# Attention scaled in PSUM, output residuals on VectorE instead of GpSimd, the last item's gates read first

**Profiler page.** How to read it: one execution, slowest core, us unless ns; L and a number is a source line. 1 busy time by engine, 2 the same in 40 slices (tenths; PEclk the granted TensorE clock), 3 DMA queues, 4 the chain that set the end, 5 groups by cost and what they waited for, 6 DMA issues and landing times.

```text
span 84.1 us, 1628 instructions; the slowest of 8 cores (82.1 to 84.1 us)
## 1 busy us (share of the span) xinstructions
PE 74.5 (89%) x581; PEld 61.1 (73%) x581; DVE 54.4 (65%) x157; ACT 57.8 (69%) x170; POOL 29.8 (36%) x62
## 2 busy tenths in 40 slices
PE   2979999999979779999999999999999969999800
PEld 1313648767746457789899999999999959999700
DVE  2019994787899989554465665676666656765670
ACT  2401348488999977669689959776977768877730
POOL 5005148972999753640005230000000489000040
PEclk9999999999999999999999999999999999999996
DMA  0889893000000000000000000000000002200001
GB/s 0 182 234 252 249 279 155 8 0 0 0 4 4 0 8 0 0 0 0 0 0 0 0 0 8 0 0 0 4 0 8 0 0 94 94 0 0 0 28 35
DMA packets 1885, 3.45 MB, mean 41 GB/s; under 512 B 339, under 2 KB 1494, under 8 KB 1750
## 3 DMA queue, kind: packets, MB, share of 16 engines
q1 hardware_dynamic: 1590, 3.03, 12.8%
q10 hardware_dynamic: 288, 0.33, 1.8%
HBM read 2.84 MB, written 0.52 MB: 40 GB/s over the span
## 4 chain that ended last, share of the span: by engine, by line
PE 58%; DVE 18%; ACT 11%; DMA 6%; issue 3%; POOL 1%; POOLq 0%
PE ps L687 12%; PE ps L755 10%; DMA X<-x_in 6%; PE ps L767 4%; PE ps L619 3%; ACT tanh_c L471 3%; PE ps L653 3%; ACT xn L489 3%; PE ps L701 3%; PE ps L700 3%; PE ps L706 3%; DVE rmin L894 3%; PE ps L599 2%; DVE cell L983 2%; ACT gate_i L465 2%
## 5 line engine op out<-in xcount | busy, mean ns | idle before, releaser
L687 PE MATMUL ps<-H,W_lstm 128*128 128x128 f32 (+2 forms) x116 | 18.3, 301 | 0.8 <-DVE H L991 0.8
L687 PEld LDWEIGHTS ps<-H,W_lstm 128*128 128x128 f32 x116 | 15.9, 191 | 1.5 <-DVE H L991 1.0
L755 PE MATMUL ps<-h,W_lstm 128*128 128x128 f32 (+2 forms) x96 | 15.4, 304 | 0.0
L755 PEld LDWEIGHTS ps<-h,W_lstm 128*128 128x128 f32 x96 | 13.5, 191 | 0.3
L471 ACT ACTIVATE tanh_c<-cell 128x256 f32<-128x256 f32 (+2 forms) x22 | 7.9, 360 | 6.8 <-DVE cell L983 4.2
L398 POOL TENSOR_SCALAR prob<-H 128x128 f32<-128x128 f32 x7 | 2.3, 324 | 25.4 <-DVE H L991 25.4
L767 PE MATMUL ps<-warm_bf 128*128 128x512 bf16 x23 | 8.2, 515 | 2.1 <-DVE ones L1004 1.6
L465 ACT ACTIVATE gate_i<-ps,half_bias 128x256 f32<-128x256 f32 (+2 forms) x22 | 9.0, 408 | 1.5 <-PE ps L755 1.3
L465 ACT ACTIVATE gate_o<-ps,half_bias 128x256 f32<-128x256 f32 (+2 forms) x22 | 9.3, 424 | 0.0
L465 ACT ACTIVATE gate_g<-ps,bias 128x256 f32<-128x256 f32 (+2 forms) x22 | 9.0, 411 | 0.0
L321 POOL TENSOR_TENSOR rstd<-veps,minus_half 128x2 f32<-128x2 f32 x8 | 5.7, 713 | 8.0 <-DVE veps L870 7.8
(11 more groups left out here) (112 smaller groups left out, 157.4 us busy)
## 6 DMA issues: line engine op xcount, KB each, us to landing
W_lstm<-WihT_in SPq DMA_DIRECT2D x1, 1024.0 KB, 8.1
W_lstm<-WhhT_in SPq DMA_DIRECT2D x1, 768.0 KB, 9.9
out<-prob SPq DMA_DIRECT2D x2, 192.0 KB, 1.9
X<-x_in SPq DMA_DIRECT2D x1, 256.0 KB, 6.1
wqkv<-W_qkv_in ACTq DMA_DIRECT2D x1, 192.0 KB, 5.9
X<-x_in ACTq DMA_DIRECT2D x1, 128.0 KB, 5.5
X<-x_in SPq DMA_DIRECT2D x1, 128.0 KB, 5.3
adj_both<-adj_in SPq DMA_DIRECT2D x1, 128.0 KB, 5.6
```

Source lines behind the costliest of these rows:

```text
L687: l = mm(as_tokens(gate_sums_of(it, gate), it), W_lstm[:, 0, it.p - 1, gate * P:(gate + 1) * P], tokens(it), start=True, stop=it.first)
L755: mm(gate_sums_of(it, gate), W_lstm[:, 1, it.p - 1, gate * P:(gate + 1) * P], before(h2, it), start=False, stop=True).then_inc(gate_sums, 1)
```

**Old kernel.**

| what | value |
|---|---|
| median of 3 runs | 85.64 us |
| the profiled execution: its time | 85.93 us |
| its span (slowest core; the 8 cores 82.1 to 84.1) | 84.1 us |
| granted TensorE clock of the 8 cores | 0.985 to 1.000 |
| busy: PE, ACT, DVE, POOL | 74.5, 57.8, 54.4, 29.8 us |
| chain of waits, by engine | PE 58%, DVE 18%, ACT 11%, DMA 6%, issue 3%, POOL 1% |
| stores of 192 KB, 64 KB: issue to landing | 1.9, 1.6 us |
| VectorE idle before the state at 72.70 us and at 77.75 us (waits for tanh) | 0.38, 0.65 us |
| GpSimd's output residuals | 66.15 to 71.66 us, 79.92 to 80.85 us |

**Reference program.**

```python
h = jnp.maximum(_layernorm(x), 0.0)
x = x + masked_attention(h, W, adj)          # 4 heads of 32
h = jnp.maximum(_layernorm(x), 0.0)
h1 = relu(einsum('ts,bsh->bth', adj, h @ Wg0 + bg0))
h  = relu(einsum('ts,bsh->bth', adj, h1 @ Wg1 + bg1))
for p in range(1, 5):
    nw = T // p
    wins = h[:, :nw * p].reshape(B * nw, p, H)
    last = lstm_last(Wih[p - 1], Whh[p - 1], bih[p - 1], bhh[p - 1], wins)
    h = h.at[:, arange(nw) * p + (p - 1)].set(last)
x = x + h
```

**Modification.**

- The scaled attention is written back to its PSUM bank instead of a buffer in SBUF, and the residual add reads it there.
- The output residuals leave GpSimd, where each was two instructions (halve, add). Each is now one VectorE instruction. For quarters 0 and 1 it stands between the cell and the state of the items (4, 1) and (4, 2) of its group; both of quarter 2 stand behind the cell of the last item but one; quarter 3 of group 0 comes at the very end.
- The early stores (quarters 0 to 2) are therefore issued once quarter 2 is ready; of the last two, group 1's is issued first.
- ScalarE reads three of the four gates of the last item ahead of the tanh of the item before it; VectorE forms the last item's cell ahead of the other's state.
- GpSimd's first sum of biases waits until all of VectorE's normalizing in the first layer is done.

```diff
-        half_h, out_sb = (T.rearrange("p a c n -> p (a c n)")[:, 0:N * B].rearrange(
-            "p (g q w b) -> p g q w b", g=GROUPS, q=Q, b=GB) for T in (prob[1], prob[0]))
+        out_sb = prob[0].rearrange("p a c n -> p (a c n)")[:, 0:N * B].rearrange(
+            "p (g q w b) -> p g q w b", g=GROUPS, q=Q, b=GB)
...
             for g in range(GROUPS):
-                sp.wait_ge(out_early[g], 1)
+                sp.wait_ge(out_early[g], Q - 1)
                 sp.dma_start(out[:, g, 0:Q - 1], out_sb[:, g, 0:Q - 1]).then_inc(out_stored, 16)
-            for g in range(GROUPS):
+            for g in reversed(range(GROUPS)):
                 sp.wait_ge(out_last[g], 1)
                 sp.dma_start(out[:, g, Q - 1], out_sb[:, g, Q - 1]).then_inc(out_stored, 16)
             sp.wait_ge(out_stored, 16 * 2 * GROUPS)
...
+            pool.wait_ge(xn_ready, 4)
             pool.wait_ge(bias_loaded, 16)
             g_.tensor_tensor(bias[:], lstm_b_sb[:, 0], lstm_b_sb[:, 1], ALU.add).then_inc(bias_summed, 1)
...
-            def add_residual(g, q, n):
-                g_.tensor_scalar(half_h[:, g, q], quarter(g, q), 0.5, 1.0, ALU.mult, ALU.mult).then_inc(halved, 1)
-                pool.wait_ge(halved, n)
-                return g_.tensor_tensor(out_sb[:, g, q], half_h[:, g, q], x2_quarter(g, q), ALU.add)
-
-            for g in range(GROUPS):
-                last_step = [it for it in items if it.p == MAX_SKIP - 1 and it.g == g][-1]
-                pool.wait_ge(h2_ready, last_step.n + 1)
-                pool.wait_ge(x2T_ready[g], 1)
-                for q in range(Q - 1):
-                    l = add_residual(g, q, (Q - 1) * g + q + 1)
-                l.then_inc(out_early[g], 1)
-            pool.wait_ge(h2_ready, steps[0][-1].n + 1)
-            add_residual(0, Q - 1, (Q - 1) * GROUPS + 1).then_inc(out_last[0], 1)
...
-            ahead = False
+            ahead = 0
             for it, after in zip(items[2:], items[3:] + [None]):
-                gates(it, it.gates[1:] if ahead else it.gates)
-                ahead = after is not None and (after.p == 1 or it.p == MAX_SKIP and not it.first)
+                gates(it, it.gates[ahead:])
+                ahead = 3 if after is items[-1] else 1 if after and it.p == MAX_SKIP and not it.first else 0
                 if ahead:
-                    gates(after, after.gates[:1])
+                    gates(after, after.gates[:ahead])
                 tanh(it)
...
-                v_.tensor_tensor(att[g][:, pair_at(half)], att_bank(g, half).rearrange("p (b h d) -> p b h d", b=PB, h=HEADS),
+                att = att_bank(g, half).rearrange("p (b h d) -> p b h d", b=PB, h=HEADS)
+                v_.tensor_tensor(att, att,
                                  rec[g][:, half].rearrange("p (h b) -> p b h", b=PB).unsqueeze(3).to_broadcast(
                                      [P, PB, HEADS, HD]), ALU.mult).then_inc(att_ready, 1)
...
                 v_.tensor_tensor(xg(g)[:, pair_at(half)], xg(g)[:, pair_at(half)],
-                                 att[g][:, pair_at(half)].rearrange("p b h d -> p b (h d)"), ALU.add)\
+                                 att_bank(g, half).rearrange("p (b c) -> p b c", b=PB), ALU.add)\
                     .then_inc(x2_ready, 1)
...
+            def add_residual(g, q):
+
+                return v_.scalar_tensor_tensor(out_sb[:, g, q], quarter(g, q), 0.5, x2_quarter(g, q), ALU.mult, ALU.add)
...
-            for it in items[2:]:
+            for it in items[2:-2]:
                 cell_part(it)
+                if it.p == MAX_SKIP and it.t:
+                    add_residual(it.g, it.t - 1).then_inc(out_early[it.g], 1)
                 state(it)
                 if it.next and it.next.n in RESIDUAL_AT:
                     read_residual(*RESIDUAL_AT[it.next.n])
+            cell_part(items[-2])
+            add_residual(0, Q - 2).then_inc(out_early[0], 1)
+            add_residual(1, Q - 2).then_inc(out_early[1], 1)
+            cell_part(items[-1])
+            state(items[-2])
+            state(items[-1])
+            dve.wait_ge(h2_ready, items[-2].n + 1)
+            add_residual(0, Q - 1).then_inc(out_last[0], 1)
```

More of the change, by code:

```diff
@@ L143, in gnn_program @@
         sum_16 = by_group("sum_16", [P, 2, HEADS * PB, N // 8])
-        att = by_group("att", [P, GB, HEADS, HD])
         shift_2 = sb("shift_2", [P, GROUPS, GB])
@@ L218, in gnn_program @@
         x2T_done, x2T_ready = ([sem(f"x2T{g}_{what}") for g in range(GROUPS)] for what in ("done", "ready"))
-        halved, out_stored = sem("halved"), sem("out_stored")
+        out_stored = sem("out_stored")
         out_early, out_last = ([sem(f"out{g}_{part}") for g in range(GROUPS)] for part in ("early", "last"))
```

**Outcome.** Run time stayed within half a per cent, down by 0.46%.

The changed kernel takes 85.23 us (median of 5 runs, 85.20 to 85.38) beside 85.75 us of the kernel before on the same chip (85.58 to 85.89). The ratio is 0.9954, 95% interval 0.9935 to 0.9973: faster by about 0.4 us by the ratio (0.5 us by the medians), where 0.8 us was forecast.

What follows compares the result with a forecast made beforehand. Bound by ScalarE's order in the attention's end, the recurrence to 68.5 us, TensorE to 79 us, then the last item's chain and store. Terms 0.05 + 0.1 + 0.4 + 0.1 + 0.15 = 0.8 us: 84.85 us, range 84.3 to 85.5.

Steps and rivals of the forecast that it cites:

- beside GpSimd's output residuals the forget product is slow: LSTMs: forget product 0.63 us instead of 0.33, on the chain; 0.4 with the state behind it, 0.1 more up to 71.7 us.
- VectorE's own residuals fit its waits: LSTMs: at 0.38 us each they fit VectorE's waits of 0.38 to 0.65 us, and TensorE leads there: 0.
- the attention's residual add falls from 1.19 to 0.42 us: Attention's end: reading PSUM speeds the add, but ScalarE starts normalizing at 29.91 us regardless; of 0.77 us only 0.05 counts.
- later bias sums: First layer: GpSimd's later bias sums free the normalizing from GpSimd: 0.1 us.
- the end gains 0.15 us: Tail: undisturbed cell 0.29 us instead of 0.58, last tanh about 0.5 us earlier, less added residuals and close last stores: 0.15.
- The strongest way to slower: End: early stores, 384 KB, delay the last ones 1 us, LSTM gain partly absorbed: 86.0 us; chance of slower 0.08.

**Why the gain was half of the forecast.**

The forecast was 0.8 us, faster; measured were 0.4 us (0.9954, interval 0.9935 to 0.9973). The main cause: the expected gains came, even larger than expected (1.02 us by the traces), but 0.73 us was given back in places that the forecast did not price, or hardly. The largest part, 0.3 us, came from GpSimd having nothing left to do. In the changed kernel its last instruction was at about 48 us, and the closing exchange of the engines behind the last store then took longer: GpSimd's two closing semaphore instructions stood 0.4 us apart instead of 0.1 us. With one 128x1 memset added for GpSimd at 77 us and nothing else changed, they stood 0.1 us apart again, the part from the last result to the end fell from 2.5 to 2.2 us, and the ratio to the kernel before became 0.9912 (0.9878 to 0.9947). The rest was the early read of a gate that the change dropped (0.23 us) and the second of two last stores issued back to back (0.17 us).

Step by step:

- The forecast said: beside GpSimd's output residuals the forget product is slow, on the chain: 0.4 us there and 0.1 us up to 71.7 us. Right, in mechanism and size: the forget product went from 0.63 to 0.33 us, the stretch from VectorE's second copy of x2T to the last item's first gate became 0.49 us shorter (21.85 to 21.36 us), and with the residuals of quarters 0 to 2 put back on GpSimd it was 0.49 us longer again (21.81 to 21.84 us).
- The forecast said: VectorE's own residuals fit its waits: 0. Right: 0.38 us each, and with one of them between a cell and its state, the state still starts 0.67 us after the cell, as before.
- The forecast said: the attention's residual add falls from 1.19 to 0.42 us, but ScalarE's order leaves 0.05 us. The add did fall to 0.42 us, and ScalarE's order did hide most of that; but it left 0.16 us, not 0.05. ScalarE's copy of oT lasts 0.42 us in the trace, yet the next instruction started 0.28 us after its start in the changed kernel. Before, it started 0.46 us after, because it waited for the shift from GpSimd, which ended at 29.88 us. The forecast had taken ScalarE for busy until it began to normalize; 0.18 us of that was this wait, and it went away with VectorE's gain.
- The forecast said: later bias sums: 0.1 us. It was 0.16 us (8.20 to 8.04 us from the first statistics to the first scores, on the cores where that stretch holds no further wait for x): VectorE's last two normalizing instructions took 0.60 us together instead of 0.82. This term and the one before it are read from the traces alone; neither edit was put back by itself.
- The forecast said: the end gains 0.15 us, after a little for two last stores close together. This step failed: the end lost 0.29 us. The last result came 0.21 us sooner, about as reckoned, but the end of the span came 0.50 us later behind it (2.49 us instead of 1.99). 0.17 us of this is the second store: its issue, on the same queue, ends 0.54 us behind the last result instead of 0.37. With group 0's store first, as it was before, this was regained and 0.14 us of VectorE's time as well. The other 0.3 us is the closing exchange above, for which the forecast had no term. The strongest way to slower had named the early stores, 384 KB issued late; with these left out altogether the end was just as long (2.5 to 2.7 us), so they cost nothing.
- Left out of the forecast, and so put at nothing: a loss between VectorE's two copies of x2T. The new expression for how many gates ScalarE reads ahead no longer has the case of the items with p = 1 (the LSTM over windows of one token). One gate of the second half of group 1 is therefore read behind a tanh instead of in the wait before it: 0.23 us. With that case put back alone the stretch was 9.14 us instead of 9.37, as before the change. The diff showed it; the description of the change did not name it.

The account closes: 0.16 + 0.16 + 0.49 + 0.21 = 1.02 us gained; 0.23 + 0.50 = 0.73 us lost (of the 0.50, 0.17 is the issue and the rest the exchange); 0.29 us remain, inside the interval of the measured ratio (0.23 to 0.56 us of 85.75).

**What to carry to other kernels.**

Where a change replaces an expression that decides the order of work, evaluate it for every item, old and new, not only for the one that the change is about. Clearing an engine of its work can cost something at the end (here 0.3 us): look at what stands behind the last store, in the closing instructions, and try a tiny late instruction on the engine that has been idle longest. When single differences are below 0.5 us and the input arrives at a different time on each core, compare the traces from landmark to landmark, on all cores, and not the spans.

**What the runs showed of the hardware.**

- GpSimd's two closing semaphore instructions stood 0.1 us apart when its last work was 3 to 13 us before the end, and 0.4 us apart when it was 35 us before. Where between 13 and 35 us this turns, and why, was not tried.
- One store of 128 KB behind the last result ended later than two of 64 KB, of which one was issued 0.3 us ahead of it: 2.9 us from the last result to the end instead of 2.5. Its issue took 0.62 us and it landed 2.2 us after it; a single one of 64 KB took 0.33 us and 1.6. But one of 192 KB took only 0.35 and 2.0 us, so it was not the size alone: the one of 128 KB wrote two separate pieces for each partition, the others one.
- With a last store on ScalarE's queue, the kernel's time exceeded the longest span by 2.07 to 2.22 us in all twelve executions, instead of 1.83 to 2.03 us in those of the other kernels made from the changed one. The cause stays open.
- A VectorE instruction with two SBUF inputs took 0.63 to 0.64 us beside GpSimd's work and 0.33 us alone (128x168); one with an input in PSUM took 0.42 us with or without it (128x256).
